# The projection bias: added to x on GpSimd, so that VectorE evicts a projection tile in one pass

## The edit

GpSimd adds the bias block to the x block in SBUF, four adds of 128x512 in float32 for each of the 16 blocks. VectorE waits for that add and evicts a tile with one instruction, where it had used an add in PSUM and a second instruction that added the bias and wrote the result. GpSimd makes the adds of blocks 0 to 10 ahead of its load of `atb`, and those of blocks 11 to 15 behind it and ahead of the first load of `wfs`.

```diff
@@ proj_evac (VectorE)
             e.wait_ge(sem["pj_t"], n + 1)
-            if t == 0:
-                e.wait_ge(sem["xn0_ld" if k % 2 == 0 else "xn1_ld"],
-                          16 * (k // 2 + 1))
-                e.wait_ge(sem["bi0_ld" if k % 2 == 0 else "bi1_ld"],
-                          16 * (k // 2 + 1))
-            e.tensor_add(bank, bank, xst[k % 2][:, t * 512:(t + 1) * 512]
-                         ).then_inc(sem["px_v"], 1)
-            e.wait_ge(sem["px_v"], n + 1)
+            e.wait_ge(sem["xb_p"], n + 1)
             e.scalar_tensor_tensor(
                 res[tile][:, c * 512:(c + 1) * 512], bank, 1.0,
-                bias_b[k % 2][:, :], op0=ALU.mult, op1=ALU.add,
+                xst[k % 2][:, t * 512:(t + 1) * 512],
+                op0=ALU.mult, op1=ALU.add,
                 accum_out=accs1[:, tile * 8 + c:tile * 8 + c + 1]
             ).then_inc(sem["pj_v"], 1)
@@ gpsimd_prog
+        def xb_add(k):
+            e.wait_ge(sem["xn0_ld" if k % 2 == 0 else "xn1_ld"],
+                      16 * (k // 2 + 1))
+            e.wait_ge(sem["bi0_ld" if k % 2 == 0 else "bi1_ld"],
+                      16 * (k // 2 + 1))
+            for t in range(4):
+                xk = xst[k % 2][:, t * 512:(t + 1) * 512]
+                e.tensor_add(xk, xk, bias_b[k % 2][:, :]
+                             ).then_inc(sem["xb_p"], 1)
+
+        for k in range(11):
+            xb_add(k)
         e.wait_ge(sem["pj_t"], 40)
         e.dma_start(out=atb[:, :], in_=At[:, :], max_dma_last_dim=8192
                     ).then_inc(sem["at_ld"], 16)
+        for k in range(11, 16):
+            xb_add(k)
```

More of the change, by code:

```diff
@@ L230, in build_nc @@
         "conv_v", "qk_t", "qk_a", "vt_t", "vt_v", "wo_t", "wo_a", "pj_t",
-        "px_v", "pj_v", "sc_t", "max_v", "exp_a", "rcp_v", "pn_v", "tp_t",
+        "xb_p", "pj_v", "sc_t", "max_v", "exp_a", "rcp_v", "pn_v", "tp_t",
         "pte_v", "o_t", "oev_a", "sq1_a", "ln_v", "var_v", "lnv_a", "rs_a",
```

## What the kernel has to compute

```python
o = jnp.einsum('bqhe,hed->bqd', o, wo) + bo
attn = o @ proj_w + proj_b            # 1024 -> 4096 columns
x = _layernorm(x + attn, axis=-1)     # the change acts on x + (o @ proj_w) + proj_b
x = _layernorm(x + ffn(x), axis=-1)
```

## Baseline

| what | value |
|---|---|
| time, median of 3 runs (us) | 1510.79 (1510.3 to 1511.89) |
| the profiled execution's own time (us) | 1513.24 |
| its span, slowest core (core 3) | 1511.7 us |
| spans of the other cores | 1494.7 to 1506.9 us |
| busy: PE, DVE, ACT, POOL | 97%, 50%, 18%, 9% |
| load of one block of `xst`, median us from issue to landing | 5.7 |
| load of `atb`, us from issue to landing (issued at 940.5 us) | 23.1 |

### One profiled run, no edit

How to read it: one execution, slowest core, us unless ns; L and a number is a source line. 1 busy time by engine, 2 the same in 40 slices (tenths; PEclk the granted TensorE clock), 3 DMA queues, 4 the chain that set the end, 5 groups by cost and what they waited for, 6 DMA issues and landing times.

```text
span 1511.7 us, 20094 instructions; the slowest of 8 cores (1494.7 to 1511.7 us)
## 1 busy us (share of the span) xinstructions
PE 1467.4 (97%) x7200; PEld 669.7 (44%) x7200; DVE 760.3 (50%) x1289; ACT 277.1 (18%) x735; POOL 142.7 (9%) x255
## 2 busy tenths in 40 slices
PE   6899999999999999999999999899999999999996
PEld 2344444444444444444444445445444444444443
DVE  5776666666666676666153986642111211211144
ACT  2231000000000000000365664312000100110034
POOL 1011111111111111113000000010000000000000
PEclk9999999999999999999999999999999999999998
DMA  8886777777777767777988352872625526427347
GB/s 206 214 218 122 115 114 114 114 116 114 116 114 112 116 112 116 113 116 118 164 149 151 109 171 93 187 161 54 115 40 98 89 49 114 78 48 126 56 154 292
DMA packets 64784, 188.18 MB, mean 124 GB/s; under 512 B 6704, under 2 KB 6832, under 8 KB 64688
## 3 DMA queue, kind: packets, MB, share of 16 engines
q0 software_dynamic: 42416, 130.04, 52.8%
q1 hardware_dynamic: 22272, 56.86, 11.1%
HBM read 300.12 MB, written 16.78 MB: 210 GB/s over the span
## 4 chain that ended last, share of the span: by engine, by line
PE 88%; DMA 6%; DVE 3%; issue 1%; ACT 1%; ACTq 0%; SPq 0%; DVEq 0%; POOLq 0%
PE psB L313 20%; PE psA L313 19%; PE psB L478 15%; PE psA L478 14%; PE psA L437 4%; PE psB L284 4%; PE psA L406 4%; DMA xs<-xT 3%; PE psA L417 2%; PE psA L427 2%; DMA bias_b<-projb 1%; DMA bias_a<-projb 1%; DMA wraw<-cw 1%; PE psB L458 1%; PE psB L488 1%
## 5 line engine op out<-in xcount | busy, mean ns | idle before, releaser
L478 PE MATMUL psA<-wfs,x1ta 128*128 128x512 bf16 x1024 | 228.2, 379 | 0.0
L478 PE MATMUL psB<-wfs,x1tb 128*128 128x512 bf16 x1024 | 226.2, 379 | 0.0
L677 DVE TENSOR_TENSOR w<-wraw 128x512 f32<-128x512 bf16 x176 | 121.5, 690 | 193.5 <-DMA wraw<-cw 191.4
L313 PE MATMUL psA<-xt,wraw 128*128 128x512 bf16 x704 | 213.4, 380 | 1.6 <-DVE wab L681 1.6
L313 PE MATMUL psB<-xt,wraw 128*128 128x512 bf16 x704 | 211.2, 379 | 0.0
L313 PE MATMUL psA<-xt,wab 128*128 128x512 bf16 x704 | 210.1, 380 | 0.0
L313 PE MATMUL psB<-xt,wab 128*128 128x512 bf16 x704 | 209.4, 379 | 0.0
L892 POOL DMA_DIRECT2D wraw<-cw x192 | 101.6, 530 | 607.3 <-PE psA L313 260.8
L478 PEld LDWEIGHTS psB<-wfs,x1tb 128*128 128x128 bf16 x1024 | 100.2, 98 | 120.8
L478 PEld LDWEIGHTS psA<-wfs,x1ta 128*128 128x128 bf16 x1024 | 99.6, 98 | 117.3
L680 DVE TENSOR_TENSOR wab<-w,wraw 128x512 bf16<-128x512 f32 x176 | 121.8, 692 | 19.4 <-DVE w L677 1.4
(11 more groups left out here) (105 smaller groups left out, 1088.2 us busy)
## 6 DMA issues: line engine op xcount, KB each, us to landing
wraw<-cw POOLq DMA_DIRECT2D x192, 384.0 KB, 4.6
wfs<-Wp POOLq DMA_DIRECT2D x32, 1024.0 KB, 8.8
xs<-xT SPq DMA_DIRECT2D x32, 513.0 KB, 17.4
xst<-xn SPq DMA_DIRECT2D x16, 1024.0 KB, 5.7
out<-stg SPq DMA_DIRECT2D x32, 512.0 KB, 4.8
pjw<-projw POOLq DMA_DIRECT2D x8, 1024.0 KB, 49.2
wqb<-wq POOLq DMA_DIRECT2D x4, 512.0 KB, 13.6
wkb<-wk POOLq DMA_DIRECT2D x2, 1024.0 KB, 27.1
```

Of the source, the lines that this page charges most:

```text
L313: mm = e.matmul(pbank((oc % 2) * 4 + comp), w, xt_ap(dc, comp), start=(dc == 0), stop=(dc == DC - 1))
L478: mm = e.matmul(pbank(half * 4 + t), x1t_tile(half, dc, t), wfs[n % NWS][:, i * 512:(i + 1) * 512], start=(dc == 0), stop=False)
L677: e.tensor_add(w02[:, :], raw[:, 0:n], raw[:, 2 * n:3 * n]).then_inc(sem["w02_v"], 1)
```

## Timing with the edit

About level: a run takes 0.22% less time than it did.

The changed kernel takes 1508.38 us (median of 20 runs), the kernel before 1511.97 us beside it. The ratio is 0.9978 with a 95% interval of 0.9972 to 0.9985: 3.3 us faster, by a difference clear of noise. Comparisons here leave out runs in which a die ran at a lower clock. The profiled execution took 1507.09 us, its span is 1505.6 us, and its slowest core is now core 7, whose projection begins at 840.6 us; that of core 3 before began at 836.7 us.

The account below looks back on a forecast made before the run. TensorE was taken to bound the kernel, in the projection too, so only its gaps could shrink. The terms 1 - 1 + 3.5 gave 3.5 us faster, about 1507.3 us, with a range of 1502 to 1512.5 us.

Parts of the forecast that it names:

- the gain between attention units: Between attention units, the shorter eviction lets the next maximum start up to 0.7 us sooner: 1 us gained over the half.
- the gain at the last block: End of projection: wfs loads issued behind the last block's adds let it land in about 6 us; 3.5 us gained.
- the loss from the adds: Between 950 and 976 us, the block's first add stands between its slow load's landing and eviction: 1 us lost.
- The rival: GpSimd adds at three times VectorE's 0.7 us make some six projection blocks late, ending near 1516 us; slower: chance 0.14.

## Looking back

### Why the prediction was right

The forecast was 1507.3 us, 3.5 us faster; measured were 1508.38 us and a ratio of 0.9978, 3.3 us. The total was right, while its terms were not the right sizes: the gain between attention units was put too small, and by the mean of the cores the gain at the last block too large and the loss from the adds too small. That these errors nearly cancel is luck.

**Main cause: VectorE was full between the attention units, and the one pass empties it.** There VectorE's instructions stood end to end for 7.41 us a unit, and TensorE, which paces the kernel, made its units 7.41 us apart as well. With one pass VectorE waits for TensorE instead, whose units are 6.96 us apart, and the projection of the first half falls from 69.26 to 67.26 us, on all cores alike: 2.0 of the 3.3 us measured. With the one pass alone, no adds on GpSimd and the bias left out, it fell to the same 67.26 us, and the whole kernel to 0.9960 of before. With both passes kept and GpSimd adding beside them, one product of VectorE grew by 0.52 us and its unit by 0.53 us, to 7.94 us.

The second cause is the wait behind the last block's load, told below. With both passes and only the order of loads changed, the first half stayed at 69.25 us and the kernel still took 0.9978 of before, as much as the whole change gives. The two causes don't add up: both shorten that one wait, and the adds take part of the gain back.

**The step that failed: the term for the gaps between attention units was mis-sized, and by a wrong mechanism.** The prediction gave 1 us, since TensorE's busy row left 1 us of 30 idle, and said that the next maximum would start sooner. It measured 2.0 us. Moving that maximum ahead of the eviction, with two passes, brought nothing (0.9996, first half 69.69 us): it is the sum of VectorE's work that counted, not its order. The row of TensorE's busy time hid about half the loss. The records of a matmul last 379 ns each, while eight tiles of 8 matmuls follow each other in 13.92 us, one every 0.22 us, so short gaps are covered by the record ahead. Between 862 and 892 us the weight loads, whose records are about 0.1 us long, were busy 13.47 us before and 14.28 us after, 6.0% more, which is near the 6.5% by which a unit of 7.41 us exceeds one of 6.96; the busy time of matmuls rose only 3.4%. The Trainium skill, Perfetto Trace Analysis, Identifying the Most-Contended Engine, says that the busy time of matmuls is no good measure of how close TensorE is to its peak, since pipelined instructions look smaller in the trace, and advises the share of peak arithmetic and the busy share of weight loads instead. This trace agrees on the weight loads, by the percentages above.

**The last block's load: right mechanism, too large a size for the mean of the cores.** The prediction said that the feed-forward weights, loaded later, would let the second half be normalized some 10 us earlier, worth 3.5 us. The first part came true: VectorE began to normalize it 15.4 us after the product with `atb` had begun on the slowest core before (1005.75 - 990.3), and 4.9 us after it on the slowest core of the changed kernel (992.05 - 987.2). The stretch between the two products with `atb` gave 53.71 - 52.25 = 1.46 us. The 3.5 us came from the slowest core, where that stretch took 54.9 us; the mean of eight was 53.7 us, and with the order of loads alone every core took 51.8 to 51.9 us, so by the mean at most 1.9 us were to be had. The time is that of the slowest core, and there the order of loads alone brought 3.3 us (1.8 to 4.8), so for it the 3.5 us are not refuted. Nor is the order the only way to it: the one pass alone reached 52.44 us.

**The adds cost more than was counted.** One us was counted as lost, for the add behind the slow load beside that of `atb`. In the chain after, a load of 13.13 us is followed by an add of 1.27 us, and TensorE's wait for that block averages 1.8 us over the cores, against 1.0 us with the one pass alone, so this term was about right. But in all the changed kernel loses, beside the one pass alone, 0.36 us in the product with wo, which the prediction had not seen, and 1.2 us in half 1, against a scatter of half 1 of about 1 us. Their ratios, 0.9978 and 0.9960, are 2.7 us apart, with intervals that just touch.

**The rival did not come.** It had a GpSimd add at 2.1 us, so that four outlast TensorE's 7.0 us for a block, and six blocks lose 1.4 us each; that is 8.4 us, so its end near 1516 us still has some 3 us of the gains in it. An add alone took 1.25 to 1.27 us, four 4.9 us, and one of them 2.3 us at most beside VectorE; four took 8.67 us while VectorE normalized the first half. Its late feed-forward weights did come, at a small price: the `wfs` loads stood in front of the first load of the low-rank weights `bmb`, for which TensorE waited 0.5 to 1.3 us on three cores.

What stays open is the exact split of the loss from the adds in half 1: its length varies by up to 6 us between cores with the loads beside that of `atb`, more than the term in question. Open too is why the slowest core, which makes the time, gains more from either part than the mean of the cores does.

### What to carry to other kernels

Look for stretches in which a supporting engine's instructions stand end to end, not for its mean load: VectorE was busy half of the span, and yet it paced TensorE while attention units ran beside the projection. In such a stretch taking work away paid, and one exchange of the order did not; elsewhere the same 0.7 us per tile paid clearly only at the end of the projection, where the last tiles waited for a load. Size a gap over all cores and by starts of matmuls, and when work moves to an engine that also issues loads, read what its order now does to those loads.

### What the runs showed of the hardware

GpSimd and VectorE slow each other, and not evenly. On core 7 of the changed kernel, timelines of GpSimd and VectorE (start us, length us, instruction, [idle before]):

```profile
909.04 4.94 POOL L911 TENSOR_TENSOR xst<-xst,bias_a 128x512 f32<-128x512 f32 x4 [3.26 <-DMA bias_a<-projb]
...
910.32 1.25 DVE L764 TENSOR_SCALAR ex_t<-ex_t 128x4 f32<-128x4 f32 x1
911.67 1.11 DVE L768 TENSOR_TENSOR msq_t<-mean_t 128x4 f32<-128x4 f32 x1
912.88 1.11 DVE L771 TENSOR_TENSOR var_t<-ex_t,msq_t 128x4 f32<-128x4 f32 x1
```

and the same instructions of the kernel before, core 3:

```profile
909.18 0.17 DVE L770 TENSOR_SCALAR ex_t<-ex_t 128x4 f32<-128x4 f32 x1
909.45 0.16 DVE L774 TENSOR_TENSOR msq_t<-mean_t 128x4 f32<-128x4 f32 x1
909.72 0.16 DVE L777 TENSOR_TENSOR var_t<-ex_t,msq_t 128x4 f32<-128x4 f32 x1
```

Operations on four elements per partition last about as long as one whole add of GpSimd (1.24 us of the 4.94 for four). They stand ahead of the ScalarE work that frees TensorE for the product with wo, which became 0.36 us longer on the mean of the cores; with the adds left out it stayed at 13.60 us. The evictions, with one operand in PSUM and one in SBUF, stayed at 0.69 us beside the same adds. The Trainium skill, GPSIMD Engine Reference, 1. Specifications, says that the two engines share SBUF interfaces, with contention where VectorE runs in a 2-port mode or reads two inputs from SBUF. The trace agrees for the operations with two SBUF inputs (0.16 to 1.11 us, and 1.23 to 1.88 us for the product of the probabilities shown further up, 2.37 us at most on any core) and for the evictions, which have one; which mode the other slowed operations ran in, no run here shows.
